# A fused pre-norm layer on eight cores: output projection three iterations later, FFN five later, first three chunks projected by weight slices

## The edit

The helpers `rope`, `feature`, `causal`, `divide`, `ln_stats` on VectorE and those on ScalarE hold the old instructions as functions of a chunk. Projections of the first three chunks are taken out of the loop. Each of wq, wk, wv (and later wo, wf) comes in four DMAs of 256 rows, and TensorE multiplies a slice with all three chunks, accumulating in the six banks, when it has landed. The normalised chunks 0 to 3 are transposed by matmuls with an identity, into the two state banks, and evicted by ScalarE and VectorE; x(0) to x(3) come over SyncE's queue. The loop starts at i=3, where the attention of chunks 0 and 1 is done, then that of 2 and 3 at i=4, and from then of chunk i-1 as before. wo is that of chunk i-5 and the FFN that of chunk i-7. wo and wf are loaded slice by slice during iterations 3 to 6, and the sign is taken in slices in iterations 5 and 6. x is loaded a second time (`xr`) for the residual, and both residuals are added in place there, from where the result is stored; `ex`, `x2` and `outb` are gone, `lnB` and `Ysb` single, and other buffers deeper. The norm statistics of the second norm are taken one iteration before its FFN, and GpSimd's queue issues the load of x(i+1) in iteration i, behind the store of iteration i-1.

```diff
-XS = 5
+P0 = 3
+WS = 4
+NX, NR = 3, 4
+def attn_of(i):
+    return {3: [0, 1], 4: [2, 3]}.get(i, [i - 1] if has(i - 1) else [])
...
-        xs = [sb(f"xs{i}", [128, D], F32) for i in range(XS)]
+        xs = [sb(f"xs{i}", [128, D], F32) for i in range(NX)]
+        xr = [sb(f"xr{i}", [128, D], F32) for i in range(NR)]
-        ln2 = [sb(f"lnB{i}", [128, D]) for i in range(2)]
+        ln1T = [sb(f"lnAT{i}", [128, 8, 128]) for i in range(4)]
+        ln2 = sb("lnB", [128, D])
-        qk = sb("qk", [128, 2 * D])
-        ex = sb("ex", [128, 2 * D])
+        qk = [sb(f"qk{i}", [128, 2 * D]) for i in range(3)]
-        vaug = [sb(f"vaug{i}", [128, H * 65]) for i in range(2)]
+        vaug = [sb(f"vaug{i}", [128, H * 65]) for i in range(4)]
-        Ysb = [sb(f"Ysb{i}", [128, D]) for i in range(2)]
-        YT = [sb(f"YT{i}", [128, 8, 128]) for i in range(2)]
+        Ysb = sb("Ysb", [128, D])
+        YT = [sb(f"YT{i}", [128, 8, 128]) for i in range(4)]
-        x2 = [sb(f"x2_{i}", [128, D], F32) for i in range(2)]
-        outb = [sb(f"outb{i}", [128, D], F32) for i in range(2)]
...
-        ITER = range(-1, N + 3)
+        ITER = range(P0, N + 7)
...
@@ tensor @@
+            def ln_transpose(c):
+                pe.wait_ge(a_ln1, c + 1)
+                if c > 0:
+                    pe.wait_ge(a_T, c)
+                    pe.wait_ge(v_T, c)
+                for half, dst in enumerate((kva, kvb)):
+                    for j in range(4):
+                        k = 4 * half + j
+                        m = pe.matmul(dst[:, j * 128:j * 128 + 128],
+                                      ln1[c % 2][:, k * 128:k * 128 + 128], ident[:],
+                                      start=True, stop=True, skip_group_check=True)
+                    m.then_inc(p_T, 1)
+            def first_slice(w, name, a, done, freed):
+                pe.wait_ge(s_w[name][a], 16)
+                for c in range(P0):
+                    if name == "wq" and a == 0:
+                        pe.wait_ge(a_T, c + 1)
+                        pe.wait_ge(v_T, c + 1)
+                    for half in range(2):
+                        if freed is not None and a == 0:
+                            pe.wait_ge(freed, 2 * c + half + 1)
+                        for k in (2 * a, 2 * a + 1):
+                            m = pe.matmul(bank(2 * c + half), ln1T[c][:, k, :],
+                                          w[:, k * D + half * 512:k * D + half * 512 + 512],
+                                          start=(k == 0), stop=(k == 7), skip_group_check=True)
+                        if a == WS - 1:
+                            m.then_inc(done, 1)
...
+            pe.wait_ge(s_t["ident"], 16)
+            for c in range(P0):
+                ln_transpose(c)
+            for a in range(WS):
+                first_slice(wq, "wq", a, p_q, None)
+            ln_transpose(P0)
+            for a in range(WS):
+                first_slice(wk, "wk", a, p_k, a_q)
+            for a in range(WS):
+                first_slice(wv, "wv", a, p_v, a_k)
...
+            for i in ITER:
+                if has(i):
+                    if i >= 4:
+                        pe.wait_ge(d_1T[i % 2], slot1(i))
+                    for half in range(2):
+                        if i == P0:
+                            pe.wait_ge(a_v, half + 1)
+                        elif has(i - 8):
+                            pe.wait_ge(v_res2, 2 * (i - 8) + half + 1)
+                        proj_half(half, ln1T[i % 4], wq, half, p_q)
+                    if i == P0:
+                        pe.wait_ge(a_v, 6)
+                    else:
+                        pe.wait_ge(v_y, attn_of(i - 1)[-1] + 1)
+                    proj_half(2, ln1T[i % 4], wk, 0, p_k)
+                    proj_half(3, ln1T[i % 4], wk, 1, p_k)
+                    proj_half(4, ln1T[i % 4], wv, 0, p_v)
+                    proj_half(5, ln1T[i % 4], wv, 1, p_v)
+                cs = attn_of(i)
+                if has(i):
+                    pe.wait_ge(a_q, 2 * (i + 1))
+                    pe.wait_ge(a_k, 2 * (i + 1))
+                    scores(cs[0])
+                    if len(cs) == 2:
+                        pe.wait_ge(a_v, 2 * (i + 1))
+                        outputs(cs[0])
+                        pe.wait_ge(v_y, cs[0] + 1)
+                        scores(cs[1])
+                c = i - 5
+                if has(c):
+                    if c == 0:
+                        for a in range(WS):
+                            pe.wait_ge(s_w["wo"][a], 16)
+                    pe.wait_ge(d_YT[c % 2], slot(c))
+                    for half in range(2):
+                        if has(i):
+                            pe.wait_ge(a_v, 2 * i + half + 1)
+                        elif i <= N + 1:
+                            pe.wait_ge(v_y, i - 1)
+                        else:
+                            pe.wait_ge(v_res1, 2 * (c - 1) + half + 1)
+                        proj_half(4 + half, YT[c % 4], wo, half, p_wo)
+                if i == N:
+                    pe.wait_ge(v_res2, 2 * (i - 8) + 2)
+                    scores(cs[0])
+                c = i - 7
+                if has(c):
+                    if c == 0:
+                        pe.wait_ge(a_sign, WS)
+                    pe.wait_ge(d_2T[c % 2], slot(c))
+                    for half in range(2):
+                        if i <= N:
+                            pe.wait_ge(a_A, 4 * i)
+                        else:
+                            pe.wait_ge(v_res2, 2 * (c - 1) + half + 1)
+                        proj_half(half, ln2T[c % 2], wf, half, p_ff)
+                if cs:
+                    if has(i - 5):
+                        pe.wait_ge(v_res1, 2 * (i - 4))
+                    outputs(cs[-1])
...
@@ vector @@
+            def ln_evict(c):
+                ve.wait_ge(p_T, 2 * c + 2)
+                ve.tensor_copy(out=ln1T[c][:, 4:8, :],
+                               in_=kvb[:].rearrange("p (k t) -> p k t", t=128)).then_inc(v_T, 1)
...
+            ln_stats(0, -1)
+            ln_stats(1, -1)
+            ln_evict(0)
+            ln_stats(2, -1)
+            ln_evict(1)
+            ln_stats(3, -1)
+            ln_evict(2)
+            ln_evict(3)
+            rope(0)
+            feature(0)
+            rope(1)
+            feature(1)
+            rope(2)
+            ln_stats(4, -1)
+            for i in ITER:
+                if i == P0:
+                    causal(0)
+                    divide(0)
+                    feature(2)
+                    causal(1)
+                    rope(3)
+                    feature(3)
+                    continue
+                if attn_of(i - 1):
+                    divide(attn_of(i - 1)[-1])
+                if has(i + 1) or has(i - 6):
+                    ln_stats(i + 1, i - 6)
+                if has(i):
+                    rope(i)
+                for n, c in enumerate(attn_of(i)):
+                    if n == 1:
+                        divide(c - 1)
+                    causal(c)
+                c = i - 5
+                if has(c):
+                    ve.wait_ge(s_r[c % NR], 16 * (c // NR + 1))
+                    ...
+                        ve.tensor_tensor(out=xr[c % NR][:, cs], in0=bank(4 + half),
+                                         in1=xr[c % NR][:, cs], op=ALU.add).then_inc(v_res1, 1)
+                if has(i):
+                    feature(i)
+                c = i - 7
+                if has(c):
+                    ve.wait_ge(a_ln2, c + 1)
+                    ...
+                        ve.tensor_tensor(out=xr[c % NR][:, cs], in0=bank(half),
+                                         in1=xr[c % NR][:, cs], op=ALU.add).then_inc(v_res2, 1)
...
@@ scalar @@
+            ln_rstd(0, -1)
+            ln_first(0)
...
+            ln_rstd(3, -1)
+            ln_first(3)
+            ln_evict(2)
+            for c in range(P0):
+                evict_q(c, 2 * c)
+            ln_evict(3)
+            for c in range(P0):
+                evict_k(c, 2 * c)
+            exponent(0)
+            for c in range(P0):
+                evict_v(c, 2 * c)
+            exponent(1)
+            for i in ITER:
+                cs = attn_of(i)
+                if cs and i > P0:
+                    state(cs[0])
+                if has(i):
+                    evict_q(i, 0)
+                if i == P0:
+                    evict_k(i, 2)
+                    exponent(2)
+                if has(i + 1) or has(i - 6):
+                    ln_rstd(i + 1, i - 6)
+                if has(i) and i > P0:
+                    evict_k(i, 2)
+                if has(i + 1):
+                    ln_first(i + 1)
+                if has(i):
+                    evict_v(i, 4)
+                for n, c in enumerate(cs):
+                    if n == 1:
+                        state(c)
+                    evict_A(c)
+                if has(i):
+                    exponent(i)
+                if has(i - 6):
```

(258 more changed lines are left out.)

368 lines of the change are left out of this document (113 added, 255 removed).

## The computation

```python
def rope(x): x1, x2 = x[..., :32], x[..., 32:]; return concat([x1*c - x2*s, x1*s + x2*c])
h = layernorm(x)
q, k, v = h @ Wq.T, h @ Wk.T, h @ Wv.T          # split into 16 heads
q, k = elu(rope(q)) + 1, elu(rope(k)) + 1
# causal linear attention, per head, over tokens t
S += k_t;  KV += outer(k_t, v_t)
Y_t = (q_t @ KV) / max(q_t @ S, 1e-6)
x = x + Y @ Wo.T
x = x + layernorm(x) @ sign(W).T
```

## Baseline

| what | value |
|---|---|
| time, median of 3 runs | 757.82 us (757.66 to 758.16) |
| profiled execution, its own time | 756.94 us |
| its span in the trace (slowest core; the cores: 752.7 to 755.3) | 755.3 us |
| TensorE matmuls busy | 640.0 us, 85% |
| VectorE busy | 455.4 us, 60% |
| ScalarE busy | 339.4 us, 45% |
| DMA queue of transposes and tables (q1), share of 16 engines' span | 35.6% |
| GpSimd's DMA queue (q0), the same share | 22.9% |
| bytes moved by DMA | 87.68 MB |

### One profiled run, no edit

One profiled execution on the slowest core, in us unless ns is written; L12 is line 12 of the kernel. 1 busy time (PEld: TensorE's weight loads), 2 busy tenths in 40 slices (PEclk: granted clock), 3 DMA queues, 4 the chain that ended last, 5 costly groups with the idle time before them and its releaser, 6 DMA issues.

```text
span 755.3 us, 13506 instructions; the slowest of 8 cores (752.7 to 755.3 us)
## 1 busy us (share of the span) xinstructions
PE 640.0 (85%) x4594; PEld 302.5 (40%) x4594; DVE 455.4 (60%) x682; ACT 339.4 (45%) x552; POOL 39.0 (5%) x73
## 2 busy tenths in 40 slices
PE   0166089999999999999999999999999999999653
PEld 0022044444444444444444444444444444444311
DVE  1021166666777776666666666677777666667530
ACT  1021745544444455555554554444445555554210
POOL 3000000000000000000000000000000000000000
PEclk9988579999999999999999999999999999999975
DMA  9999525675676755466565665466555455544321
GB/s 160 183 188 168 110 56 98 127 126 112 117 116 119 98 116 124 108 108 121 126 128 126 126 126 124 114 114 126 115 102 131 98 105 112 123 98 85 88 80 42
DMA packets 183874, 87.68 MB, mean 116 GB/s; under 512 B 170240, under 2 KB 170240, under 8 KB 183808
## 3 DMA queue, kind: packets, MB, share of 16 engines
q1 hardware_dynamic: 169392, 42.78, 35.6%
q0 software_dynamic: 14416, 44.04, 22.9%
HBM read 38.57 MB, written 16.78 MB: 73 GB/s over the span
## 4 chain that ended last, share of the span: by engine, by line
DVE 35%; issue 22%; PE 20%; ACT 10%; DMA 7%; another core or an unknown queue 3%; DVEq 1%; ACTq 1%; POOL 0%; SPq 0%; POOLq 0%
PE R L130 19%; DMA wv<-wvT 6%; DVE Asb L369 5%; DVE rot L354 4%; DVE qk L348 4%; DVE rot L342 4%; ACT qk L460 4%; DVE bn L300 3%; DVE outb L401 3%; DVE bn L307 3%; ACT lnA L455 3%; DVE ex L357 3%; DVE phi L391 1%; ACT lnB L448 1%
## 5 line engine op out<-in xcount | busy, mean ns | idle before, releaser
L130 PE MATMUL R<-wq,lnAT 128*128 128x512 bf16 x512 | 121.9, 393 | 46.9 <-DMA lnAT<-lnA 38.4
L130 PE MATMUL R<-wo,YT 128*128 128x512 bf16 x512 | 120.1, 389 | 15.9 <-ACT vaug L467 8.7
L130 PE MATMUL R<-wf,lnBT 128*128 128x512 bf16 x512 | 118.0, 384 | 8.3 <-DMA lnBT<-lnB 8.3
L342 DVE TENSOR_TENSOR rot<-qk,tabS_s 128x2048 bf16<-128x2048 bf16 x32 | 39.2, 1225 | 140.5 <-ACT qk L460 140.5
L130 PE MATMUL R<-wv,lnAT 128*128 128x512 bf16 x512 | 117.1, 382 | 6.5 <-DMA wv<-wvT 6.5
L130 PE MATMUL R<-wk,lnAT 128*128 128x512 bf16 x512 | 115.7, 379 | 0.0
L130 PEld LDWEIGHTS R<-wq,lnAT 128*128 128x128 bf16 x512 | 49.2, 100 | 108.1 <-issue 58.6
L428 ACT ACTIVATE lnv<-mv,epsc 128x2 f32<-128x2 f32 x36 | 10.7, 297 | 174.7 <-DVE mv L319 146.5
L479 ACT ACTIVATE ex<-ex 128x2048 bf16<-128x2048 bf16 x32 | 61.3, 1915 | 56.1 <-DVE ex L357 56.1
L130 PEld LDWEIGHTS R<-wo,YT 128*128 128x128 bf16 x512 | 48.9, 100 | 76.8 <-issue 26.6
L130 PEld LDWEIGHTS R<-wf,lnBT 128*128 128x128 bf16 x512 | 50.6, 99 | 70.6 <-issue 11.8
(11 more groups left out here) (48 smaller groups left out, 593.7 us busy)
## 6 DMA issues: line engine op xcount, KB each, us to landing
xs<-x POOLq DMA_DIRECT2D x32, 512.0 KB, 4.7
out<-outb POOLq DMA_DIRECT2D x32, 512.0 KB, 5.0
wq<-wqT POOLq DMA_DIRECT2D x1, 2048.0 KB, 21.4
wk<-wkT POOLq DMA_DIRECT2D x1, 2048.0 KB, 34.7
wv<-wvT POOLq DMA_DIRECT2D x1, 2048.0 KB, 46.8
wo<-woT POOLq DMA_DIRECT2D x1, 2048.0 KB, 60.6
wf<-wfT POOLq DMA_DIRECT2D x1, 2048.0 KB, 73.9
tabS_s<-tabS SPq DMA_DIRECT2D x1, 512.0 KB, 6.1
```

The lines of the kernel that those rows point to most:

```text
L130: m = pe.matmul(bank(b), lhs[:, k, :], w[:, k * D + half * 512:k * D + half * 512 + 512], start=(k == 0), stop=(k == 7))
L342: ve.tensor_tensor(out=rot[:].rearrange("p (h x j) -> p h x j", x=2, j=32), in0=swapped, in1=tabS[:, i * 64:(i + 1) * 64].rearrange("p (x ...
```

## Expected

TensorE was taken to bound the middle. Iteration 5 starting near 112 us, then 33, 496, 10, 32 and 25 us, gave a 708 us span, about 709.5 us with 1.6 us beyond the span; range 697 to 727.

## On the chip

Run time went up by 8.6%.

The changed kernel took 819.16 to 828.87 us (three executions, middle 820.67) against 757.66 to 758.16 us before: a ratio of 1.086, 95% interval 1.077 to 1.094. It is 8.6% slower, where a gain of 6% was forecast.

What follows compares the result with a forecast made beforehand.

Steps and rivals of the forecast that it cites:

- TensorE bounds the middle at 19.85 us a period: Middle iterations: TensorE limits the pace, at the old kernel's period from iteration 3 to 4, nearly all matmuls that stay.
- the drain behind the last full iteration: End of the old kernel: iteration 32 begins near 694 us and some 61 us follow, up to 755.3.
- The load of x(i+1) uses some 2 us of the 4.4 us of idle time ahead of the rotation: Start of each iteration: x, loaded behind the store in 4.7 us, delays the norm statistics, mostly within the rotation's idle time.
- A wait stretches the period by its own length, less the slack: Full iterations: if waiting for x made periods 22 us, 25 would cost 54 us more, ending near 763; slower had chance 0.04.
- The second read fits the DMA engines and is off the path: Whole kernel: loading x a second time for the residual fits the DMA engines and adds nothing to the critical path.
- Three chunks are projected by about 54 us, and iteration 5 starts near 112 us: Front: wv still lands near 51 us; at iteration 5's start five chunks are projected and four attended.
- iterations 3 and 4: Front: each does a projection of some 10.5 us and two attentions that can't overlap it; 57 us for both.
- the old front: Front of the old kernel: iteration 2 begins at 100.03 us with two chunks projected, ScalarE waiting for the last weight.
- The drain takes 67 us: End: iteration 32 10 us, four of wo and FFN alone 32 us, the last chunk's residual to store 25 us.
- Iterations 5 and 6: Behind the front: two iterations without FFN, 33 us together.
- the 25 periods: Middle: 25 full iterations, 496 us together.

## Looking back

### Why the prediction was wrong

The main cause of the measured outcome is the place of one load. In iteration i the changed kernel issues the load of x(i+1) behind the store of the iteration before, and the norm statistics could start about 2 us after its issue. It lands 7.7 us after issue (median in the middle of the run), VectorE stands for it (147.6 us over the run, 135.3 of them from iteration 7 to 31), and ScalarE's eviction of k, TensorE's scores and wo follow. A period from iteration 7 on took 23.68 us, against 20.12 us before. With that load issued one iteration sooner and nothing else altered, the period was 19.36 us and the time 718.77 to 719.94 us instead of 819.16 to 828.87: 24 x 4.32 = 104 us of period, against the 101 us by which the two profiled executions differ. With the late load put alone into the kernel before, that one went from about 756 to 909 us. Nearly all of the second read's bytes taken out changed little (812.28 to 822.27 us).

- *TensorE bounds the middle at 19.85 us a period.* Nearly right for the kernel before, whose periods were 20.12 us in the mean (the forecast took the one from iteration 3 to 4 for all, so the drain behind the last full iteration was 54 us there and not 61), and right for the change once x comes in time (19.36 us, no pause of TensorE); wrong for the kernel as changed, where the ring of store, load, statistics, rotation and residual sets the period.
- *The load of x(i+1) uses some 2 us of the 4.4 us of idle time ahead of the rotation.* This is the step that failed. The late load was named as the way to a slower kernel, and priced at 22 us a period and 763 us; 23.68 us and 820.67 us came. It was given too little weight for two reasons. The load was taken at its median of before, 4.7 us; behind the store it took 8.2 us, and some 1.4 us of the difference went when it was put ahead of the store. And idle time ahead of an instruction was taken for slack. In the kernel before, a load that came 5.08 us late left the rotation's 4.00 us of idle time where they were, since they are ScalarE's norms and its eviction of k, which follow on the 1/std of the same x. In the changed order the idle time ahead of the rotation, with x in time, is 2.11 us, and what ends it there is TensorE's product of k; at most that much is slack.
- *A wait stretches the period by its own length, less the slack.* The forecast priced nothing else, and here a second loss came on top. Between iterations 7 and 31 TensorE waited 54.3 us for k and 14.6 us for v, and wo, the output projection and so the first large matmuls behind these pauses, took 145.2 us over the run against 117.7 us with x in time. The granted clock of these iterations was 0.93, and 1.00 with x in time; in one such period it was 1.00 until the pauses and 0.64 to 0.70 while wo ran. So the pauses were paid for a second time: TensorE's matmuls were busy for 518.8 us in these iterations and for 485.5 us with x in time. The waits of 54.3 and 14.6 us and these 33.3 us make 102 us; the iterations took 101 us longer.
- *The second read fits the DMA engines and is off the path.* Right: with x in time and a DMA share of 0.75 TensorE waited for 1.9 us in all of iterations 7 to 31, and with late loads, cutting its bytes did not help.
- *Three chunks are projected by about 54 us, and iteration 5 starts near 112 us.* They were by 62, and it started at 119.98; iterations 3 and 4 took 57.9 us, forecast 57. TensorE stood for 7.31 us between the first weight slices until chunk 2 was transposed: ScalarE's eviction of it stands behind the norm of chunk 3, whose x was issued at 10.11 us, beside the weights, and reached the statistics at 25.50 us. This is read from the trace, and was not tried. That ScalarE held up the old front, as the forecast has it, is so: it waited 21.9 us for the last weight, ahead of the sign.
- *The drain takes 67 us.* From the end of iteration 31 (746.1) to the end of the span (819.1) it took 73 us. Iterations 5 and 6 took 38 us, forecast 33. With the late load cured these three terms (the front, iterations 5 and 6, the drain) are still 21 us over, the 25 periods of 19.4 us are 10.5 us under, and so the kernel ends near 719 and not at the forecast 709.5 us.

So most of the forecast gain is there as soon as the load leads: a ratio of 0.952 (0.949 to 0.954), some 37 us. The place of the one line that issues x took back 101 us.

### What to carry to other kernels

When stages of a pipeline are moved, follow each prefetch: what releases it, what stands ahead of it in its queue, and who needs it how soon. If the thing that releases a load is the end of an iteration and the reader stands at the start of the next, what the load takes beyond the little work in between is in the period; issue it a whole iteration ahead if a buffer allows (here one was free). Don't take the idle time ahead of an instruction for slack before you have seen that what ends it does not depend on the late thing; and take a load's latency from loads that are issued at that point of the iteration, not from the median of another place.

### What the runs showed of the hardware

- A load of 512 KB on GpSimd's queue took 4.2 to 4.8 us to land (medians of the eight cores) where it was issued 2.4 us ahead of the iteration's store, 5.1 to 6.3 us directly ahead of it, and 6.7 to 7.7 us directly behind it. The first figure is of the kernel before, whose load also goes out sooner against the transposes; the other two differ only in the order of load and store, and by 0.54 us in the moment of issue.
- The cores of the changed kernel drift apart: spans of 791.6 to 819.1 us in one execution at about the same granted clock (0.914 to 0.937), where those of the kernel before lie within 2.6 us. Its loads took 5.2 to 12.7 us to land on the slowest core. A late load alone does not bring the drift: with it put into the kernel before, the spans lay within 5.2 us (902.2 to 907.4). What does is not shown.
- Behind pauses of 2.3 us in all, in an iteration that was full otherwise, 16 matmuls took 5.3 instead of 3.6 us. The granted clock was 1.00 ahead of the pauses (full speed, 2.4 GHz) and 0.64 to 0.70 while these matmuls ran, with 0.50 (1.2 GHz) from 451 to 453 us; it was back at 1.00 from 454 us on, TensorE having been full since the pauses.
